# Adding up weighted edge slots by matmuls with the identity instead of a tree of vector adds

## The chip, the cores and the metric

The kernel runs on one core of one Trainium2 chip. The metric is the device time of one execution in microseconds (us); a lower time is better. TensorE multiplies matrices, VectorE (DVE in the rows) and ScalarE (ACT) compute element by element, GpSimd (POOL) issues the indirect gathers here, and SyncE (SP) issues other transfers.

## The reference

The program computes one block of a graph network with 6250 nodes of 256 features: a normalization, an edge-conditioned graph convolution, a linear attention mixer with its feed-forward, and then a mixture of four experts whose gate comes from graph attention (`_L0_ffn_ref`). The change lies in that graph attention. Cut to what matters (`M` nodes, 4 heads by 4 experts, 131072 edges and a loop at each node):

```
a_src = (h * att_src).sum(-1);  a_dst = (h * att_dst).sum(-1)
e = leaky_relu(a_src[src] + a_dst[dst], negative_slope=0.2)
e_max = segment_max(e, dst);  ee = exp(e - e_max[dst])
denom = segment_sum(ee, dst)
alpha = ee / (denom[dst] + 1e-16)
agg = segment_sum(h[src] * alpha[:, :, None], dst) + b_gat
scores = layernorm(agg).reshape(M, HEADS, NUM_EXPERTS).mean(1)
# top 2 of 4 experts, softmax of their scores = the gate g
out = sum over experts of g * (gelu(x @ W1[e] + b1[e]) @ W2[e] + b2[e])
```

## The kernel before

Earlier stages sort the edges by target and write, for each edge, a row of 20 floats (4 attention logits, 16 values) into `erow` in HBM, so that the edges of one node lie one behind the other. They also write the experts' outputs to `eo_dram`. The function `attend_and_combine` is the last stage of the program, and the change lies in it alone.

Nodes lie on the 128 partitions in 49 tiles (`NT`); a group is four tiles (`G`), so there are 12 full groups (`NG`) and a last one of a single tile. Each node takes `K` = 32 slots of edges per round; the number of rounds is read at run time from the largest number of in-edges. Every engine has its own loop over rounds and groups, and semaphores order the engines; the waits inside the loop are counted from the round.

For group i, in the numbering from 0:

- GpSimd gathers, tile by tile, 128 runs of 32 rows (2560 bytes each) into one of two buffers `el` (line 2544), as soon as `weigh` of the group before last has read that buffer (`s_read`).
- VectorE's `scores` (lines 2600 to 2611) adds the shifts, applies the leaky ReLU, takes the new maximum `mn` over the slots, subtracts it into `e` and copies it to `m`. The copy signals `s_sub`.
- ScalarE takes the exponential of `e` (33 slots: 32 edges, and in slot 32 the factor by which the running sums are rescaled) into `pr` (line 2516). It waits until the sums of group i-2, whose buffer of `pr` it takes, are done (`s_sum`).
- VectorE's `weigh` (lines 2618 to 2629) multiplies the values by the weights into `pr`, four instructions for the four tiles, and puts the rescaled running sums into slot 32.
- VectorE's `add_up` (lines 2639 and 2642) adds the 33 slots by halving in five instructions and one more into `sums`.

VectorE's order is `scores(i)`, `add_up(i-1)`, `weigh(i)`. When all rounds are over, VectorE computes the gate `g` from `sums` (lines 2679 to 2736), starting behind the write of `starti` (line 2581); then ScalarE spreads it over diagonals, TensorE multiplies the expert rows with them (line 2563) and GpSimd stores the result. During the rounds SyncE loads 16 blocks of 512 KB of expert rows ahead (line 2504), each behind the `weigh` of a set group.

Of the kernel before, what the change touches and what calls it, by code (L numbers as in the profile page):

```python
# [13 lines left out]
F32 = mybir.dt.float32  # L14
BF16 = mybir.dt.bfloat16
I32 = mybir.dt.int32
ALU = mybir.AluOpType
ACT = mybir.ActivationFunctionType
# [2388 lines left out]
def attend_and_combine(nc, A, M, out):  # L2407
# [2 lines left out]

    K = SLOTS
    EB = 4
    with ExitStack() as ctx:
        def sb(name, shape, dt=F32):
            return ctx.enter_context(nc.sbuf_tensor(name, shape, dt))

        sem = semaphores(nc, ctx)

        el = sb("el", [P, 2, G, K * ROWC])
        start = sb("start5", [P, NT])  # L2420
        end = sb("end5", [P, NT])
        starti = sb("starti5", [P, NT], I32)
        left = sb("left5", [P, NT])
        slot = sb("slot5", [P, K], I32)
        slotf = sb("slotf5", [P, K])
        mask = sb("mask5", [P, NT, K])
        shift = sb("shift5", [P, NT, K, HEADS])
        e = sb("e5", [P, G, K + 1, HEADS])
        mn = sb("mn", [P, G, HEADS])
        pr = sb("pr5", [P, 2, G, K + 1, ROWC])  # L2430
        m = sb("m5", [P, NT, HEADS])
        sums = sb("sums5", [P, NT, ROWC])
        den = sb("den5", [P, NT, HEADS])
# [8 lines left out]
        sel = sb("sel5", [P, NT, NE])  # L2442
        g = sb("g5", [P, NT, NE])
        eo = sb("eo5", [P, EB, G, NE, D])
        ps_c = [ctx.enter_context(nc.psum_tensor(f"ps_c5{b}", [P, G, D], F32)) for b in range(2)]

        spare = shift[:, :, :, :].rearrange("p t k h -> p (t k h)")
# [8 lines left out]
        s_w = sem("s_w5")  # L2456
        s_slot = sem("s_slot5")
        s_round = sem("s_round5")
        s_el = [sem(f"s_el{b}") for b in range(2)]
        s_eo = [sem(f"s_eo{b}") for b in range(EB)]  # L2460
        s_d = sem("s_d5")
        s_dl = sem("s_dl5")
# [1 line left out]
        s_sub = sem("s_sub5")  # L2464
        s_exp = sem("s_exp5")
        s_sum = sem("s_sum5")
        s_read = [sem(f"s_read5{b}") for b in range(2)]
        s_gs = sem("s_gs5")
        s_ge = sem("s_ge5")
        s_gd = sem("s_gd5")  # L2470
# [7 lines left out]
        def accs(i):  # L2478
            return acc[:, i % 4, :, :]

        USES = [NG // 2 + 1, NG // 2]
        READS = [16 * (NG // 2 * G + 1), 16 * (NG // 2 * G)]

        def landed(i):
            return 16 * (NE + i // EB)
# [1 line left out]
        def groups():  # L2487
            return [(i, G if i < NG else 1) for i in range(NG + 1)]
# [6 lines left out]
        with nc.Block() as block:  # L2495
            @block.sync
            def _(sp):
                for t, name in ((bgat, "bgat"), (fg, "fg"), (fb, "fb")):
                    sp.dma_start(t[:, :], A[name].partition_broadcast(P)).then_inc(s_w, 16)
                for i in range(EB):  # L2500
                    for x in range(NE):
                        n = 1 + (i * NE + x) * (NG - 2) // (EB * NE)
                        sp.wait_ge(s_read[n % 2], n // 2 + 2)
                        sp.dma_start(eo[:, i, :, x, :], M["eo_dram"][:, i * G:i * G + G, x, :]).then_inc(s_eo[i], 16)
                for i, T in groups()[EB:]:
                    sp.wait_ge(s_out[i % EB], i // EB)
                    sp.dma_start(eo[:, i % EB, 0:T, :, :], M["eo_dram"][:, i * G:i * G + T, :, :]).then_inc(s_eo[i % EB], 16)

            @block.scalar
            def _(act):  # L2510
                with act.Fori(0, rounds(act)) as turn:
                    for i, T in groups():
                        act.wait_ge(s_sub, turn * (NG + 1) + (i + 1))

                        act.wait_ge(s_sum, turn * (NG + 1) + max(i, 1))
                        nc.scalar.activation(pr[:, i % 2, 0:T, :, HC:ROWC], e[:, 0:T, :, :], ACT.Exp).then_inc(s_exp, 1)
                act.wait_ge(s_gs, 1)
                nc.scalar.activation(g[:, :, :], g[:, :, :], ACT.Exp).then_inc(s_ge, 1)

                def spread(i, T):  # L2520

                    for t in range(T):
                        n = i * G + t
                        if n >= G:
                            act.wait_ge(s_dr2, n - G + 1)
                        for x in range(1, NE):
                            y = nc.scalar.activation(dgm[:, t, x - 1, :], M["ident"][:, :], ACT.Copy, scale=g[:, n, x:x + 1])  # L2527
                        y.then_inc(s_dg, 1)

                act.wait_ge(s_gd, 1)  # L2530
                for i, T in groups():
                    spread(i, T)

            @block.gpsimd
            def _(pool):
                with pool.Fori(0, rounds(pool)) as turn:
                    pool.wait_ge(s_round, turn + 1)
                    pool.sem_inc(s_go, 1)
                    for i, T in groups():
                        b = i % 2  # L2540
                        pool.wait_ge(s_read[b], turn * USES[b] + (i // 2 + 1))
                        pool.sem_inc(s_go, 1)
                        for t in range(T):
                            pool.indirect_dma_start(el[:, b, t, :], None, M["erow"],  # L2544
                                                    bass.IndirectOffsetOnAxis(ap=starti[:, i * G + t:i * G + t + 1], axis=0)).then_inc(s_el[b], 16)

                for i, T in groups():
                    pool.wait_ge(s_out[i % EB], i // EB + 1)
                    rows, p = (T * P, P) if T == G else (LAST, LAST)
                    pool.dma_start(out[i * (G * P):i * (G * P) + rows, :].rearrange("(t p) d -> p t d", p=p), accs(i)[0:p, 0:T, :]).then_inc(s_st[i % 4], 16)  # L2550
                for b in range(4):
                    pool.wait_ge(s_st[b], 16 * ((NG + 4 - b) // 4))

            @block.tensor
            def _(pe):
                for i, T in groups():
                    pe.wait_ge(s_eo[i % EB], landed(i))
                    if i >= 2:
# [10 lines left out]
            def _(dve):  # L2569
# [1 line left out]
                a = M["rows"][:, :, 0:HEADS]  # L2571
                c.done(nc.vector.tensor_copy(start[:, :], M["off"][:, 0:NT]))
                c.done(nc.vector.tensor_copy(left[:, :], M["deg"][:, 0:NT]))
                for b in range(2):
                    dve.sem_inc(s_read[b], 1)
                dve.sem_inc(s_sum, 1)
                c.last()
# [12 lines left out]
                                                   M["adst"][:, :, None, :].broadcast_to([P, NT, K, HEADS]), ALU.add))  # L2590

                def scores(i, T, s, turn):
                    b = i % 2
                    here = slice(i * G, i * G + T)
                    row = el[:, b, 0:T, :].rearrange("p t (k c) -> p t k c", c=ROWC)
                    le = e[:, 0:T, 0:K, :]
                    dve.wait_ge(s_el[b], turn * READS[b] + 16 * (i // 2 * G + T))

                    dve.wait_ge(s_exp, turn * (NG + 1) + (i + 1))
                    s.done(nc.vector.tensor_tensor(le, row[:, :, :, 0:HEADS], shift[:, here, :, :], ALU.add))  # L2600
# [5 lines left out]
                    s.done(nc.vector.tensor_tensor(mn[:, 0:T, :], mn[:, 0:T, :], m[:, here, :], ALU.max))  # L2606
                    s.last()
                    s.done(nc.vector.tensor_tensor(e[:, 0:T, K, :], m[:, here, :], mn[:, 0:T, :], ALU.subtract))
                    s.done(nc.vector.tensor_tensor(le, le, mn[:, 0:T, None, :].broadcast_to([P, T, K, HEADS]), ALU.subtract))  # L2609
                    s.last()  # L2610
                    nc.vector.tensor_copy(m[:, here, :], mn[:, 0:T, :]).then_inc(s_sub, 1)

                def weigh(i, T, s, turn):
                    b = i % 2
                    here = slice(i * G, i * G + T)
                    dve.wait_ge(s_exp, turn * (NG + 1) + (i + 2))
                    for t in range(T):
                        x = nc.vector.tensor_tensor(pr[:, b, t, 0:K, 0:HC].rearrange("p k (h c) -> p k h c", c=NE),  # L2618
                                                    el[:, b, t, :].rearrange("p (k c) -> p k c", c=ROWC)[:, :, HEADS:].rearrange("p k (h c) -> p k h c", c=NE),
                                                    pr[:, b, t, 0:K, HC:ROWC, None].broadcast_to([P, K, HEADS, NE]), ALU.mult)  # L2620
                        if t < T - 1:
                            s.done(x)
                    x.then_inc(s_read[b], 1)
                    scale = pr[:, b, 0:T, K, HC:ROWC]
                    s.done(nc.vector.tensor_tensor(pr[:, b, 0:T, K, 0:HC].rearrange("p t (h c) -> p t h c", c=NE),  # L2625
                                                   sums[:, here, 0:HC].rearrange("p t (h c) -> p t h c", c=NE),
                                                   scale[:, :, :, None].broadcast_to([P, T, HEADS, NE]), ALU.mult))
                    s.last()
                    s.done(nc.vector.tensor_tensor(scale, scale, sums[:, here, HC:ROWC], ALU.mult))

                def add_up(i, T, s, turn):

                    b = i % 2
                    here = slice(i * G, i * G + T)
                    dve.wait_ge(s_read[b], turn * USES[b] + (i // 2 + 2))
                    w = K // 2
                    while w:
                        s.last()
                        s.done(nc.vector.tensor_tensor(pr[:, b, 0:T, 0:w, :], pr[:, b, 0:T, 0:w, :], pr[:, b, 0:T, w:2 * w, :], ALU.add))  # L2639
                        w //= 2  # L2640
                    s.last()
                    nc.vector.tensor_tensor(sums[:, here, :], pr[:, b, 0:T, 0, :], pr[:, b, 0:T, K, :], ALU.add).then_inc(s_sum, 1)

                begin(0)
                c.done(nc.vector.tensor_tensor(den[:, :, :], a, M["adst"][:, :, :], ALU.add))
# [12 lines left out]
                c.last()  # L2658

                with dve.Fori(0, rounds(dve)) as turn:  # L2660
                    s = Steps(dve, s_dl, turn, 5 + 13 * (NG + 1) + NG * (G - 1))
                    shifts(s)
                    dve.wait_ge(s_round, turn + 1)

# [2 lines left out]
                    s.last()  # L2667
                    for i, T in groups():
                        scores(i, T, s, turn)
                        if i:  # L2670
                            add_up(i - 1, G, s, turn)
                        weigh(i, T, s, turn)
                    add_up(NG, 1, s, turn)

                    dve.wait_ge(s_sum, turn * (NG + 1) + (NG + 2))
                    begin(turn + 1)
# [122 lines left out]
```

## Time and profile before

| | |
|---|---|
| median of three runs | 2876.54 us (2869.51 to 2879.32) |
| profiled execution: its time, its span | 2871.14 us, 2869.5 us |
| whole program: PE, DVE, ACT, POOL busy | 72%, 52%, 27%, 60% |
| stage of the rounds, from the first score to the write of `starti` | 2634.67 to 2763.77 us |
| instructions of line 2618 (`weigh`, one for each tile) | 49, so there is one round |
| last stage with TensorE (line 2563) | from 2787.54 us to the end |

The span is the time from the first instruction to the last in the trace of one execution; the time of that execution is 1.6 us longer. Busy shares are means over the whole program, whose stages have different limits, so the stage has to be read by itself.

### The profile page before, as it was taken

How to read it: one execution, taken by the hardware profiler on the slowest of the kernel's cores; microseconds unless marked ns; L12 is line 12 of the kernel's file. 1: busy time of each engine (PE TensorE's matmuls, PEld its weight loads, DVE VectorE, ACT ScalarE, POOL GpSimd, SP SyncE). 2: the span in 40 equal slices, each digit the busy share in tenths (PEclk: the TensorE clock that was granted, in tenths of full speed). 3: DMA queues.
4: the chain of work that ended last, by engine and by line, in shares of the span. 5: the costliest groups of instructions: out<-in, count | busy, mean ns of one | idle time of the engine just before them, and what ended most of it. 6: DMA issues, size and time to landing. Idle time of an engine off the chain costs nothing. (4 is left out here: it accounts for less than half of the span.)

```text
span 2869.5 us, 32601 instructions
## 1 busy us (share of the span) xinstructions
PE 2074.5 (72%) x10560; PEld 1404.4 (49%) x10560; DVE 1504.7 (52%) x3056; ACT 761.3 (27%) x1254; POOL 1712.6 (60%) x1689
## 2 busy tenths in 40 slices
PE   2577787899988899989788499999999960000018
PEld 2344565555555555655466366666666650000016
DVE  7778566556655566665378333333333330004984
ACT  1223344333333333333244211111111110000015
POOL 2544566466656666666255377777777777775411
PEclk9788899999999999999899699999999985555559
DMA  6844456644444444443333422222222221112627
GB/s 205 258 128 138 131 153 198 221 129 131 133 118 129 118 123 137 124 119 110 99 111 105 90 54 54 54 54 54 54 54 54 54 47 17 17 17 65 216 70 328
DMA packets 273392, 320.68 MB, mean 112 GB/s; under 512 B 98529, under 2 KB 228022, under 8 KB 272216
## 3 DMA queue, kind: packets, MB, share of 16 engines
q0 software_dynamic: 68416, 133.35, 19.0%
q1 hardware_dynamic: 160280, 144.68, 16.4%
q10 hardware_dynamic: 44544, 40.69, 4.5%
q8 instruction: 87, 1.43, 0.2%
q14 instruction: 65, 0.53, 0.1%
HBM read 241.24 MB, written 77.32 MB: 111 GB/s over the span
## 5 line engine op out<-in xcount | busy, mean ns | idle before, releaser
L747 POOL DMA_INDIRECT c_xg<-xb_dram,src x784 | 785.9, 1002 | 490.2 <-PE ps_a L787 258.8
L2167 POOL DMA_INDIRECT er<-row_dram,gi x784 | 742.8, 947 | 240.6 <-issue 214.4
L2563 PE MATMUL ps_c<-eo,shift 128*128 128x256 f32 x294 | 68.3, 389 | 444.9 <-ACT shift L2527 441.2
L2222 PE MATMUL ps_em<-zT_all,ew 128*128 128x512 f32 (+1 forms) x832 | 351.7, 575 | 25.8 <-DMA eb_r<-in_eb 25.4
L774 PE MATMUL ps_e<-c_we,c_eaT 64*128 64x256 f32 x1568 | 241.0, 428 | 151.3 <-DVE c_xg L1104 147.5
L2241 PE MATMUL ps_en<-ew,hid 128*128 128x256 f32 x1568 | 347.0, 379 | 0.6 <-DVE deg L2357 0.6
L2241 PEld LDWEIGHTS ps_en<-ew,hid 128*128 128x128 f32 x1568 | 297.5, 190 | 61.0 <-issue 23.2
L2287 ACT ACTIVATE hid<-ps_em,eb 128x512 f32<-128x512 f32 (+1 forms) x208 | 137.3, 663 | 569.0 <-PE ps_em L2222 568.6
L2382 DVE TENSOR_TENSOR eo<-ps_en,eb_r 128x1024 f32<-128x1024 f32 (+1 forms) x52 | 60.5, 1163 | 424.0 <-PE ps_en L2241 424.0
L2563 PEld LDWEIGHTS ps_c<-eo,shift 128*128 128x128 f32 x294 | 56.0, 194 | 456.9 <-issue 449.5
L956 ACT ACTIVATE c_xg<-c_xg 128x1024 f32<-128x1024 f32 x196 | 205.9, 1055 | 256.6 <-DVE c_xg L1104 224.2
L774 PEld LDWEIGHTS ps_e<-c_we,c_eaT 64*128 64x128 f32 x1568 | 150.0, 199 | 233.8 <-issue 193.8
L2222 PEld LDWEIGHTS ps_em<-zT_all,ew 128*128 128x128 f32 x832 | 150.5, 191 | 188.0 <-issue 161.5
L1104 DVE TENSOR_TENSOR c_xg<-ps_e,c_xg 128x1024 f32<-128x1024 f32 x196 | 235.4, 1216 | 6.2 <-DMA c_xg<-xb_dram,src 4.2
L902 PE MATMUL ps_x<-xn 128*128 128x512 f32 (+1 forms) x416 | 188.5, 583 | 10.5 <-ACT xn L1009 4.2
L787 PE MATMUL ps_a<-c_xg,c_inwin 128*64 128x256 f32 x1568 | 193.7, 390 | 0.3
L911 PE MATMUL ps_x<-xn 128*128 128x256 f32 x784 | 184.9, 390 | 0.8 <-ACT xn L1009 0.4
L911 PEld LDWEIGHTS ps_x<-xn 128*128 128x128 f32 x784 | 148.3, 194 | 30.5 <-issue 10.4
L2349 DVE TENSOR_TENSOR hot_lo<-cols,lo 128x2560 bf16<-128x2560 f32 (+1 forms) x52 | 144.7, 2784 | 1.8
L787 PEld LDWEIGHTS ps_a<-c_xg,c_inwin 128*64 128x64 f32 x1568 | 106.7, 138 | 76.7 <-issue 31.8
L2403 DVE TENSOR_SCALAR mosti<-most 128x1 int32<-128x1 f32 x1 | 0.2, 155 | 260.7 <-POOL most L2180 260.7
L902 PEld LDWEIGHTS ps_x<-xn 128*128 128x128 f32 x416 | 70.7, 190 | 82.9 <-issue 75.3
(292 smaller groups left out, 2821.4 us busy)
## 6 DMA issues: line engine op xcount, KB each, us to landing
c_eaT<-in_eaT SPq DMA_DIRECT2D x196, 128.0 KB, 3.7
eo_dram<-eo ACTq DMA_DIRECT2D x48, 512.0 KB, 2.9
eo<-eo_dram SPq DMA_DIRECT2D x8, 2048.0 KB, 12.0
c_xg<-xb_dram,src POOLq DMA_INDIRECT x784
er<-row_dram,gi POOLq DMA_INDIRECT x784
c_xl<-xn_dram SPq DMA_DIRECT2D x24, 512.0 KB, 4.9
c_xm<-xm_dram SPq DMA_DIRECT2D x24, 512.0 KB, 4.4
erow<-c_none ACTq DMA_DIRECT2D x1, 10240.0 KB, 45.2
```

The source lines that it names most:

```text
L747: pool.indirect_dma_start(xg[:, k % NB, b, :], None, M["xb_dram"], bass.IndirectOffsetOnAxis(ap=M["src1"][:, k * B + b:k * B + b + 1], axi ...
L774: t = pe.matmul(ps_e[x][:, b * D:(b + 1) * D], eaT[r * ED:(r + 1) * ED, k % 2, x, j, :], we[r * ED:(r + 1) * ED, :], start=True, stop=True)
L787: t = pe.matmul(ps_a[w * WIN:(w + 1) * WIN, k % 2, 0:D], inwin[:, k % 2, b, :], xg[:, k % NB, b, :], start=(j == 0), stop=(j == WB - 1), t ...
L902: m = pe.matmul(ps[:, 0:w], mw1[:, k, u.c * P:(u.c + 1) * P], y2T[:, k, 0:w], start=(k == 0), stop=(k == KD - 1))
L911: m = pe.matmul(ps[:, t % 2 * D:(t % 2 + 1) * D], hid[:, c, t * P:(t + 1) * P], mw2[:, c, :], start=(c == 0), stop=(c == KH - 1))
L956: nc.scalar.activation(here, here, ACT.Relu).then_inc(s_msg, 1)
L1104: nc.vector.tensor_tensor(here, ps_e[x][:, :], here, ALU.add).then_inc(s_sum, 1)
L2167: pool.indirect_dma_start(er[:, r, b, :], None, M["row_dram"], bass.IndirectOffsetOnAxis(ap=gi[:, r, b:b + 1], axis=0)).then_inc(s_get[r], 16)
L2222: m = pe.matmul(ps_m[n % (KE - 1)][:, 0:w], w1[:, e, k, c * P:(c + 1) * P], xT[:, k, at], start=(k == 0), stop=(k == KD - 1))
L2241: m = pe.matmul(ps_n[b][:, t, :], hid[:, b, c, t * P:(t + 1) * P], w2[:, e, c, :], start=(c == 0), stop=(c == KE - 1))
L2287: nc.scalar.activation(hid[:, b, c, 0:w], ps_m[(u * KE + c) % (KE - 1)][:, 0:w], ACT.Gelu, bias=b1[:, e * KE + c:e * KE + c + 1]).then_inc ...
L2349: nc.vector.tensor_tensor(hot_lo[:, b, 0:n, :], cols[:, None, :].broadcast_to([P, n, P]), lo[:, at][:, :, None].broadcast_to([P, n, P]), A ...
```

## The change

VectorE's `add_up` is left out. TensorE adds up the 33 slots of a group: 33 matmuls with the 128x128 identity as weights and slot k of all four tiles (80 columns) as the moving operand accumulate in PSUM (`ps_s`, two buffers). ScalarE copies the result into `sums` (`keep`), for group i-2 behind the exponential of group i. The exponential now waits for TensorE's sums (`s_sm`). VectorE's order is `scores(i)`, `weigh(i)`. In `scores` the subtraction signals ScalarE, and the copy to `m` stands behind it. The gathered rows have three buffers instead of two; to make room, the mask of the slots lies in the memory of `pr`, where it is needed only ahead of the first group.

```diff
+    EL = 3
...
-        el = sb("el", [P, 2, G, K * ROWC])
+        el = sb("el", [P, EL, G, K * ROWC])
...
-        mask = sb("mask5", [P, NT, K])
...
+        mask = pr[:, :, :, :, :].rearrange("p b t k c -> p (b t k c)")[:, 0:NT * K].rearrange("p (t k) -> p t k", k=K)
...
+        ps_s = [ctx.enter_context(nc.psum_tensor(f"ps_s5{b}", [P, G, ROWC], F32)) for b in range(2)]
...
-        s_el = [sem(f"s_el{b}") for b in range(2)]
+        s_el = [sem(f"s_el{b}") for b in range(EL)]
...
-        s_read = [sem(f"s_read5{b}") for b in range(2)]
+        s_wd = sem("s_wd5")
+        s_sm = sem("s_sm5")
+        s_read = [sem(f"s_read5{b}") for b in range(EL)]
...
-        USES = [NG // 2 + 1, NG // 2]
-        READS = [16 * (NG // 2 * G + 1), 16 * (NG // 2 * G)]
+        USES = [len(range(b, NG + 1, EL)) for b in range(EL)]
+        READS = [16 * sum(G if i < NG else 1 for i in range(b, NG + 1, EL)) for b in range(EL)]
...
-                        sp.wait_ge(s_read[n % 2], n // 2 + 2)
+                        sp.wait_ge(s_read[n % EL], n // EL + 2)
...
+                    def keep(i, T):
...
+                        act.wait_ge(s_sm, turn * (NG + 1) + (i + 2))
+                        nc.scalar.activation(sums[:, i * G:i * G + T, :], ps_s[i % 2][:, 0:T, :], ACT.Copy).then_inc(s_sum, 1)
...
-                        act.wait_ge(s_sum, turn * (NG + 1) + max(i, 1))
+                        act.wait_ge(s_sm, turn * (NG + 1) + max(i, 1))
...
+                        if i >= 2:
+                            keep(i - 2, G)
+                    keep(NG - 1, G)
+                    keep(NG, 1)
...
-                        b = i % 2
-                        pool.wait_ge(s_read[b], turn * USES[b] + (i // 2 + 1))
+                        b = i % EL
+                        pool.wait_ge(s_read[b], turn * USES[b] + (i // EL + 1))
...
+                pe.sem_inc(s_sm, 1)
+                with pe.Fori(0, rounds(pe)) as turn:
+                    for i, T in groups():
+                        b = i % 2
+                        pe.wait_ge(s_wd, turn * (NG + 1) + (i + 1))
+                        pe.wait_ge(s_sum, turn * (NG + 1) + max(i, 1))
+                        for k in range(K + 1):
+                            y = pe.matmul(ps_s[b][:, 0:T, :], M["ident"][:, :], pr[:, b, 0:T, k, :], start=(k == 0), stop=(k == K))
+                        y.then_inc(s_sm, 1)
...
-                for b in range(2):
+                for b in range(EL):
...
-                    b = i % 2
+                    b = i % EL
...
-                    dve.wait_ge(s_el[b], turn * READS[b] + 16 * (i // 2 * G + T))
+                    dve.wait_ge(s_el[b], turn * READS[b] + 16 * (i // EL * G + T))
...
-                    s.done(nc.vector.tensor_tensor(le, le, mn[:, 0:T, None, :].broadcast_to([P, T, K, HEADS]), ALU.subtract))
...
-                    nc.vector.tensor_copy(m[:, here, :], mn[:, 0:T, :]).then_inc(s_sub, 1)
+                    nc.vector.tensor_tensor(le, le, mn[:, 0:T, None, :].broadcast_to([P, T, K, HEADS]), ALU.subtract).then_inc(s_sub, 1)
+                    s.done(nc.vector.tensor_copy(m[:, here, :], mn[:, 0:T, :]))
...
-                    b = i % 2
+                    b, l = i % 2, i % EL
...
-                                                    el[:, b, t, :].rearrange("p (k c) -> p k c", c=ROWC)[:, :, HEADS:].rearrange("p k (h c) -> p k h c", c=NE),
+                                                    el[:, l, t, :].rearrange("p (k c) -> p k c", c=ROWC)[:, :, HEADS:].rearrange("p k (h c) -> p k h c", c=NE),
...
-                    x.then_inc(s_read[b], 1)
+                    x.then_inc(s_read[l], 1)
...
-                    s.done(nc.vector.tensor_tensor(scale, scale, sums[:, here, HC:ROWC], ALU.mult))
...
-                def add_up(i, T, s, turn):
...
-                    b = i % 2
-                    here = slice(i * G, i * G + T)
-                    dve.wait_ge(s_read[b], turn * USES[b] + (i // 2 + 2))
-                    w = K // 2
-                    while w:
-                        s.last()
-                        s.done(nc.vector.tensor_tensor(pr[:, b, 0:T, 0:w, :], pr[:, b, 0:T, 0:w, :], pr[:, b, 0:T, w:2 * w, :], ALU.add))
-                        w //= 2
-                    s.last()
-                    nc.vector.tensor_tensor(sums[:, here, :], pr[:, b, 0:T, 0, :], pr[:, b, 0:T, K, :], ALU.add).then_inc(s_sum, 1)
+                    nc.vector.tensor_tensor(scale, scale, sums[:, here, HC:ROWC], ALU.mult).then_inc(s_wd, 1)
...
-                    s = Steps(dve, s_dl, turn, 5 + 13 * (NG + 1) + NG * (G - 1))
+                    s = Steps(dve, s_dl, turn, 5 + 7 * (NG + 1) + NG * (G - 1))
...
-                        if i:
-                            add_up(i - 1, G, s, turn)
...
-                    add_up(NG, 1, s, turn)
...
```

## Rows read from the trace of the kernel before

**Rows 1.** Windows, the stage (length; busy PE, PEld, DVE, ACT, POOL; clock; DMA share; GB/s)

```profile
2636.00:2765.00 129.00, 0.00 (x0) 0.00 (x0) 122.68 (x246) 8.03 (x13) 48.43 (x42) 0.50 0.54 175
```

**Rows 2.** Chain of waits, one piece (start us, us, what)

```profile
2696.96 1.50 DVE pr L2639
```

**Rows 3.** Timeline, one group (start, us, engine, line, shapes, count, idle before)

```profile
2652.22 0.69 DVE L2600 TENSOR_TENSOR e<-el,shift 128x512 f32<-128x512 f32 x1
...
2654.97 0.17 DVE L2608 TENSOR_TENSOR e<-m,mn 128x16 f32<-128x16 f32 x1
2655.06 0.68 DVE L2609 TENSOR_TENSOR e<-e,mn 128x512 f32<-128x512 f32 x1
...
2655.95 3.51 DVE L2639 TENSOR_TENSOR pr<-pr 128x1280 f32<-128x1280 f32 x5
2655.99 0.64 ACT L2516 ACTIVATE pr<-e 128x528 f32<-128x528 f32 x1 [9.62 <-DVE m L2611]
...
2659.66 2.49 DVE L2618 TENSOR_TENSOR pr<-el,pr 128x512 f32<-128x512 f32 x4
...
2662.48 0.69 DVE L2600 TENSOR_TENSOR e<-el,shift 128x512 f32<-128x512 f32 x1
```

**Rows 4.** Timeline, exponential and `weigh` of the first group

```profile
2638.44 0.64 ACT L2516 ACTIVATE pr<-e 128x528 f32<-128x528 f32 x1 [21.47 <-DVE m L2611]
2639.11 2.50 DVE L2618 TENSOR_TENSOR pr<-el,pr 128x512 f32<-128x512 f32 x4 [0.71 <-ACT pr L2516]
...
2641.96 0.69 DVE L2600 TENSOR_TENSOR e<-el,shift 128x512 f32<-128x512 f32 x1
```

**Rows 5.** Timeline, end of the twelfth `weigh` and end of the stage

```profile
2755.42 0.29 DVE L2600 TENSOR_TENSOR e<-el,shift 128x128 f32<-128x128 f32 x1
...
2763.77 0.19 DVE L2581 TENSOR_SCALAR starti<-start 128x49 int32<-128x49 f32 x1
```

**Rows 6.** Timeline of TensorE, narrow matmuls of earlier stages

```profile
56.43 4.76 PE L268 MATMUL ps_z<-ident,xn 128*128 128x128 f32 x24 [5.68 <-DVEq L318]
...
1465.97 3.43 PE L1923 MATMUL ps_gh<-g_wgat,zT_all 128*128 128x16 f32 x16
1469.24 1.20 PE L1901 MATMUL ps_gn<-g_gb,g_pick 128*128 128x256 f32 x2
...
1480.05 1.04 PE L1913 MATMUL ps_gy<-ident,g_y2n 128*128 128x128 f32 x8
1480.92 1.86 PE L1923 MATMUL ps_gh<-g_wgat,zT_all 128*128 128x16 f32 x16
1482.62 0.68 PE L1901 MATMUL ps_gn<-g_gb,g_pick 128*128 128x256 f32 x2
```

**Rows 7.** Windows for the clock at those matmuls, columns as in rows 1

```profile
1466.00:1468.00 2.00, 2.00 (x12) 2.00 (x11) 1.97 (x2) 0.00 (x0) 2.00 (x1) 0.50 0.00 0
1480.00:1482.00 2.00, 2.00 (x20) 1.95 (x18) 0.71 (x4) 0.87 (x2) 1.55 (x1) 1.00 0.00 0
...
60.00:62.00 2.00, 1.19 (x9) 0.95 (x7) 2.00 (x1) 1.68 (x3) 2.00 (x1) 0.90 1.05 349
64.00:66.00 2.00, 0.00 (x0) 0.00 (x0) 2.00 (x7) 0.00 (x0) 0.00 (x0) 0.50 0.97 332
```

**Rows 8.** Timeline of GpSimd, first and last gather of one group

```profile
2652.70 1.04 POOL L2544 DMA_INDIRECT el<-erow,starti  x1 [4.69 <-DVE pr L2618]
...
2656.87 1.40 POOL L2544 DMA_INDIRECT el<-erow,starti  x1 [0.30 <-issue]
```

**Rows 9.** Windows, one period, columns as in rows 1

```profile
2652.22:2662.48 10.26, 0.00 (x0) 0.00 (x0) 9.88 (x20) 0.64 (x1) 4.65 (x4) 0.50 0.69 230
```

**Rows 10.** Groups by line, ScalarE (busy us, mean ns; idle before)

```profile
L1977 ACT ACTIVATE zT_all<-ps_gy 128x128 f32<-128x128 f32 x2 | 0.5, 278 | 2.7 <-PE ps_gy L1913 2.7
```

**Rows 11.** One line's instructions, TensorE (duration ns min/median/max; first and last start)

```profile
L1923 PEld LDWEIGHTS ps_gh<-g_wgat,zT_all x196: 190/192/338, 1465.8 to 1604.7; 128*128 128x128 f32 x196
L1923 PE MATMUL ps_gh<-g_wgat,zT_all x196: 182/263/376, 1466.0 to 1604.8; 128*128 128x16 f32 x196
```


## The prediction, made before the changed kernel ran

> **What bounds the kernel now.** I read the page's 40 slices first, then the stage by windows, then the chain, then one group of the stage instruction by instruction. The stage that the change touches lies between 2634 and 2764 us. In its 129 us window VectorE is busy 122.68 us, ScalarE 8.03 and TensorE nothing, at a granted clock of 0.50 [rows 1]. The chain of waits runs through VectorE alone there, and the tree of adds is one of its longest pieces [rows 2]. So a us taken off VectorE inside this stage is a us of the program, until something else is later. The following stage starts with work on VectorE that reads all sums, so nothing overlaps the two.
>
> One group of four node tiles takes from one first add (L2600) to the next: 2652.22 to 2662.48, 10.26 us [rows 3]. The reader is to see three parts: scores of the next group from 2652.22 to 2655.95, then `add_up` of the group before from 2655.95 to 2659.66, that is 3.71 us, then `weigh` from 2659.66 to 2662.48, that is 2.82 us. The exponential of ScalarE (0.64 us, started at 2655.99) lies wholly under `add_up`.
>
> **The change, part by part.**
>
> *The adds leave VectorE:* -3.71 us per group.
>
> *The cover of the exponential goes.* `weigh` waits for it, and `add_up` stood between. What that costs uncovered is seen in the first group, where there was no group before to add up: ScalarE starts at 2638.44, VectorE goes on at 2639.11 [rows 4], so 0.67 us, and 0.04 us from VectorE's end to ScalarE's start (2655.95 to 2655.99 in [rows 3]): 0.71 us.
>
> *The copy of the maxima* (L2611) fills the time from the end of L2609 (2655.06 and 0.68, 2655.74) to 2655.95 [rows 3]. It goes behind the signal to ScalarE and lies inside those 0.71 us. -0.21 us.
>
> *The subtraction L2609* now waits for L2608. Before it started at 2655.06, while L2608 ran to 2655.14 [rows 3]; with the gap of some 0.03 us that a wait leaves elsewhere it starts at 2655.17. +0.11 us.
>
> Period after: 10.26 - 3.71 + 0.71 - 0.21 + 0.11 = 7.16 us. The first group has no `add_up` to lose and only gains 0.10, so its `weigh` ends at 2641.86 in place of 2641.96 [rows 4]. Eleven periods follow to the end of the twelfth `weigh`: 2641.86 + 78.76 = 2720.6, where before it was 2755.42 [rows 5]. That is 34.8 us.
>
> *TensorE's 33 matmuls per group,* 128x128 identity against 80 columns. No such matmul is in the trace, but it stands between two that are: the same weight size with 16 columns takes (1482.62 - 1480.92) / 16 = 0.106 us at granted clock 1.00 and (1469.24 - 1465.97) / 16 = 0.204 us at 0.50; with 128 columns it takes (1480.92 - 1480.05) / 8 = 0.109 us at 1.00 [rows 6, 7]. At 0.50 the 24 transposes of 128 columns took 4.76 us, 0.198 us each, with the clock up near the end of them. So the column count hardly matters here and 80 columns cost what both ends cost. A group is 33 x 0.109 = 3.6 us at full clock, at most 33 x 0.204 = 6.7 at half. I take the middle, because the rows show bursts like this one: the clock is 0.90 in the window in which the burst of 24 ends (56.43 and 4.76, 61.19), and 0.50 again from 64 us on, in the pause before the next such burst [rows 6, 7]. Counted so, 24 matmuls in 4.76 us and nine more at 0.109: 5.7 us. All three values are under 7.16 us, so TensorE is hidden inside the stage: `pr` has two buffers, and the sums of group i are wanted only before the exponential of group i+2. From the end of `weigh` i that is 7.16 us of the next period and its 3.63 us of scores, 10.8 us.
>
> *ScalarE's copies,* 128x80 out of PSUM: the nearest row is 0.278 us for 128x128 [rows 10]. They stand behind exponentials on an engine that is idle for over 90% of the stage, and TensorE waits for the copy two groups back, made long before. Nothing, up to the last two.
>
> *The end.* Here the cover is gone. After the twelfth `weigh` (2720.6) TensorE must still do the twelfth group (5.7 us) and the single tile of the thirteenth (33 matmuls, by now at full clock: 3.6 us with 20 columns, as the 16-column row says), ScalarE copies 0.28, and the hand-overs take about 0.1 each, three of them. VectorE's last scores and `weigh` are done earlier. That is 2720.6 + 5.7 + 3.6 + 0.3 + 0.3 = 2730.5, where `starti` is written; before, 2763.77 [rows 5]. Of the 34.8 us 1.5 are given back: 33.3 us. All at full clock gives 2728.4 (35.4 us), all at half 2734.7 (29.1 us).
>
> *Three buffers for the gathered rows.* With the period 7.16 us and two buffers a gather could start only at the end of the `weigh` that empties its buffer, one period ahead of its use. With three it has two periods, 14.3 us. GpSimd issues a group in 2652.70 to 2658.27, 5.57 us [rows 8], under 7.16. The last of the four took 1.40 us, the first 1.04; four of 1.40 with gaps of 0.30 would be 6.8 us, still under the period. The transfers: a period with two loads of expert rows keeps the DMA engines 0.69 of 10.26 us busy, 7.1 us [rows 9], just under 7.16, and not every period has two (16 loads over ten periods). So the queue runs nearly full but does not grow. The first group lands as before. The mask that moves into `pr` is written and read before the first group; nothing.
>
> The sum, against the profiled execution: 2871.14 - 33.3 = 2837.8. That execution was 5.4 us under the median of the three runs, so for the median 2876.54 - 33.3 = 2843.
>
> **Rivals.**
>
> *TensorE stays at its lower level.* For it: in the pause behind such a burst the clock fell to 0.50 [rows 7]. Against it: in that burst the clock did come up before the end, and here the pause is only 1.5 us (7.16 less 5.7). Time: 33 x 0.204 = 6.7 and the hand-overs, about 7.1 us, a hair under the period; the tail costs 4.2 us more: 2876.5 - 29.1 = 2847. By the Trainium skill (TensorE: Matmul & The Clock Gate, HAM oscillation) matmul bursts broken by waits find the array throttled again each time, which speaks against this change; the windows at 60 and 64 us [rows 7] agree for a pause of over 5 us, but none here shows one of 1.5.
>
> *Gathers become the bound.* Rows for one group, with the expert rows, need nearly the whole period of DMA time, and the two kinds share the engines. If the DMAs move no more than the 230 GB/s of the period before [rows 9], with some 2.15 MB per group (four times 128 rows of 2560 B, and 1.6 loads of 0.52 MB), the period is 2.15 / 0.23 = 9.3 us, and the gain shrinks by 11 x 2.2 = 24 us: 2867. Against it: in a period with 230 GB/s the engines stood idle 31% of the time, as they did not have more to do. Halfway, 8.2 us, is 2855.
>
> *TensorE becomes the bound, and the kernel slower.* If weight load and matmul did not overlap, with the identity reloaded 33 times, each pair would cost 0.190 + 0.263 us [rows 11], 33 x 0.453 = 15 us per group. The stage is then 12 x 4.7 us longer than before, with a tail of 30 us: about 2950. It decides against the change from 10.26 / 33 = 0.31 us per matmul. Against it: 0.106 to 0.204 us in rows with the same weights. An access of four pieces of 20 columns per matmul is what no row shows.
>
> **How the numbers follow.** The forecast (2838 to 2847) has 0.68, the lower clock throughout 0.12, late gathers 0.13 (2850 to 2867), a slow TensorE 0.05; 0.02 is left for a wait that takes back all. The median of the runs before is known to some 5 us, and 0.3% is 8.6 us, about what a measurement of this kernel can tell from no change. The range runs from 2835 (all at full clock, and a median nearer to the profiled run) to 2860 (late gathers to beyond their halfway). Faster by over 0.3%: all of the first two and nearly all of the third, 0.92. Within 0.3%: 0.03. Slower: 0.05.
>
> **What would show it.** Line L2600 returns every 7.2 us; `weigh` waits about 0.5 us for the exponential each time, and for nothing on DMA; TensorE shows 429 new matmuls, with its bursts of 3.6 to 6.7 us inside the period; `starti` is written some 10 us behind the twelfth `weigh`; the other stages keep their times, the last one still starting with TensorE at 0.50. I am wrong if L2600 waits for `el`, if the exponential waits for TensorE, or if a matmul takes over 0.2 us.

## The result and the profile after

The changed kernel is slower by some 2%: 2933.58 us median (2926.12 to 2944.7, 8 runs) against 2876.35 us (2868.08 to 2880.68, 8 runs), a ratio of 1.0205 with a 95% interval of 1.0184 to 1.0226. The forecast was 2843 us, so it had the wrong sign. The profiled execution took 2932.42 us, 61.3 us more than the one of before. The stage alone accounts for that: `starti` is written at 2824.85 us in place of 2763.77 [rows 5], 61.1 us later; ahead of the stage the times are the same to within 1 us.

The chain of waits of the kernel after, over the stage (start us, us, what):

```profile
2641.14 0.19 DVE pr L2652
2641.32 0.04 issue
2641.37 183.24 PE ps_s L2576 x858
2824.61 0.02 issue
2824.63 0.20 ACT sums L2519
```

The kernel before had pieces of VectorE here [rows 2]; now there is one piece of TensorE, 183 us long, without a gap. Its count is the second thing to see: 13 groups of 33 matmuls are 429, and the trace has 858.

The same stage as one window, then 20 us of it with VectorE at work and 20 us with VectorE nearly idle (columns as in rows 1), and the costliest lines of the stage (busy us, mean ns of one; idle before):

```profile
2641.40:2824.40 183.00, 183.00 (x858) 183.00 (x858) 72.20 (x153) 9.00 (x24) 40.33 (x37) 0.50 0.35 116
2656.00:2676.00 20.00, 20.00 (x95) 20.00 (x95) 11.64 (x23) 1.37 (x4) 6.13 (x6) 0.50 0.48 160
...
2796.00:2816.00 20.00, 20.00 (x96) 20.00 (x95) 0.94 (x3) 0.68 (x3) 0.00 (x0) 0.50 0.00 1
```

```profile
L2576 PEld LDWEIGHTS ps_s<-pr,ident 128*128 128x128 f32 x858 | 183.1, 333 | 296.6 <-DVE pr L2652 296.6
L2576 PE MATMUL ps_s<-pr,ident 128*128 128x80 f32 x792 | 169.2, 421 | 296.5 <-DVE pr L2652 296.5
...
L2576 PE MATMUL ps_s<-pr,ident 128*128 128x20 f32 x66 | 14.2, 380 | 0.0
```

TensorE is busy in all 183 us, and the granted clock is 0.50 in all of them (1.00 is the full clock). A pair of weight load and matmul comes every 183.24 / 858 = 0.2136 us, with 80 columns (169.2 / 792) as with the 20 of the single tile (14.2 / 66 = 0.215). The pace is the same whether VectorE is busy for 11.64 of 20 us or for 0.94, so the two engines' use of `pr` side by side does not set it. VectorE, busy for 122.68 of 129 us before [rows 1], works 72 of 183.

One group in the timeline of after (columns as in rows 3):

```profile
2673.42 0.69 DVE L2623 TENSOR_TENSOR e<-el,shift 128x512 f32<-128x512 f32 x1
...
2676.38 0.69 DVE L2633 TENSOR_TENSOR e<-e,mn 128x512 f32<-128x512 f32 x1
...
2683.99 0.64 ACT L2525 ACTIVATE pr<-e 128x528 f32<-128x528 f32 x1 [13.31 <-PE ps_s L2576]
2684.54 0.22 ACT L2519 ACTIVATE sums<-ps_s 128x80 f32<-128x80 f32 x1
2684.67 2.50 DVE L2641 TENSOR_TENSOR pr<-el,pr 128x512 f32<-128x512 f32 x4 [7.51 <-ACT pr L2525]
...
2687.42 0.68 DVE L2623 TENSOR_TENSOR e<-el,shift 128x512 f32<-128x512 f32 x1
```

The period is 14.0 us where it was 10.26 [rows 3]. The scores are done at 2677.07, but the exponential starts at 2683.99: it waits for TensorE to free the buffer of `pr`. VectorE has then waited 7.51 us for the exponential. The end of the stage:

```profile
2786.06 0.29 DVE L2623 TENSOR_TENSOR e<-el,shift 128x128 f32<-128x128 f32 x1
...
2824.85 0.19 DVE L2604 TENSOR_SCALAR starti<-start 128x49 int32<-128x49 f32 x1 [26.90 <-ACT sums L2519]
```

The first row is the end of the twelfth `weigh`, the second the write of `starti`: 38.8 us, 26.9 of them idle, where rows 5 have 8.35.

### The profile page after: what moved, and what is told of

Read it like the earlier page. It is cut to its first block and busy times, and to the rows that moved or that the text cites. A ratio compares the mean times of both kernels' runs of the same rounds, so it can differ in the third digit from the quotient of the medians.

```text
span 2930.7 us, 34186 instructions
## 1 busy us (share of the span) xinstructions
PE 2256.3 (77%) x11418; PEld 1586.3 (54%) x11418; DVE 1461.0 (50%) x2978; ACT 763.3 (26%) x1267; POOL 1708.9 (58%) x1689
## 5 line engine op out<-in xcount | busy, mean ns | idle before, releaser
L2576 PE MATMUL ps_s<-pr,ident 128*128 128x80 f32 (+1 forms) x858 | 183.2, 418 | 296.5 <-DVE pr L2652 296.5
L2576 PEld LDWEIGHTS ps_s<-pr,ident 128*128 128x128 f32 x858 | 183.1, 333 | 296.6 <-DVE pr L2652 296.6
```

Of the source, the lines that this page charges most:

```text
L2576: y = pe.matmul(ps_s[b][:, 0:T, :], M["ident"][:, :], pr[:, b, 0:T, k, :], start=(k == 0), stop=(k == K))
```

## Experiments

Theory A, formed from this trace: a float32 matmul is carried out as two pairs of weight load and matmul, and at a clock of 0.50 each pair of this stream costs 0.2136 us; 66 x 0.2136 = 14.1 us per group, over VectorE's 7.2. Rivals: B, a fixed hold per group (hand-over, code); C, the moving operand, in four pieces of 20 columns, is slow to read. The trace of after speaks against C already, as the single tile's operand is one piece of 20 columns and its pairs cost the same. And of the clock: whether anything could hold it up. The diffs are against the changed kernel; line numbers in the rows are those of each run's own kernel. The ratios are against the kernel before on the same chip (2872.12 us median in the first four runs, 2873.48 in the last three); a ratio is estimated with its 95% interval and is not exactly the quotient of the two medians.

**Half of the slots.**

```diff
-                        for k in range(K + 1):
+                        for k in range(0, K + 1, 2):
```

> TensorE adds up only slots 0, 2, ..., 32, 17 of the 33; the other 16 slots are left out of the sums. Theory A (each float32 matmul is carried out as two pairs of weight load and matmul, and each pair costs 0.2135 us while the granted clock stays at 0.50): 34 pairs, 7.26 us per group, 13 groups from 2641.4, the sums end at 2736 in place of 2824.85 us: 2933.6 - 89 = 2845 us, and the clock stays at 0.50. Theory B (a fixed hold per group: a hand-over, a wait of TensorE for the copy of two groups back or a fetch of its code): the group keeps most of its 14.1 us, 2900 to 2930 us. By A alone the step that failed is the count of 33 where there are 66.

Measured: 2839.93 us, ratio 0.9896 (0.9877 to 0.9915). One window of the stage, the waits of `weigh` (us in total, times, longest) and the pairs (duration ns min/median/max, first and last start):

```profile
2680.00:2700.00 20.00, 20.00 (x95) 20.00 (x95) 17.55 (x37) 2.30 (x6) 13.19 (x12) 0.50 0.91 295
```

```profile
DVE pr L2641 <- ACT pr L2525: 7.8, 13, 0.6
```

```profile
L2576 PEld LDWEIGHTS ps_s<-pr,ident x442: 285/333/334, 2643.2 to 2737.2; 128*128 128x128 f32 x148
```

442 pairs are 13 groups of 34. From 2643.2 to 2737.2 that is 0.213 us each, at 0.50, so a group takes 7.25 us, and `weigh` waits 0.6 us for the exponential, which no longer waits for TensorE. B is out: half of the matmuls took half of the time. The low clock alone did little harm here: with 34 pairs per group, near the 33 of the forecast, the kernel is about 32 us faster than before (33.3 were forecast), though it leaves out 16 of the 33 slots.

**Three slots per matmul.**

```diff
-                        for k in range(K + 1):
-                            y = pe.matmul(ps_s[b][:, 0:T, :], M["ident"][:, :], pr[:, b, 0:T, k, :], start=(k == 0), stop=(k == K))
+                        for k in range(0, K + 1, 3):
+                            y = pe.matmul(ps_s[b][:, 0:T, :], M["ident"][:, :], pr[:, b, 0:T, k:k + 3, :].rearrange("p t k c -> p t (k c)"), start=(k == 0), stop=(k + 3 > K))
...
+                def keep(i, T):
+                    dve.wait_ge(s_sm, turn * (NG + 1) + (i + 2))
+                    nc.vector.tensor_reduce(sums[:, i * G:i * G + T, :], ps_s[i % 2][:, 0:T, :].rearrange("p t (k c) -> p t c k", c=ROWC), AX.X, ALU.add).then_inc(s_sum, 1)
...
                         scores(i, T, s, turn)
+                        if i >= 2:
+                            keep(i - 2, G)
                         weigh(i, T, s, turn)
```

> All 33 slots are added, three to a matmul: 11 matmuls of 240 columns, and VectorE adds the three partial sums out of PSUM while it waits for the exponential; ScalarE copies nothing. Theory A (weight loads set the pace): 22 pairs of 240 columns. If the clock comes up (240 columns take some 0.2 us then), 4.4 us per group, VectorE bounds the stage with 7.2 us, 2841 us. If it stays at 0.50, 0.4 us per pair, 8.8 us per group, 2865 us. Theory C (the operand in four pieces sets the pace, by its columns): 0.64 us per pair, 14.1 us per group as before, 2930 us.

Measured: 2833.86 us, ratio 0.9871 (0.9853 to 0.989), the fastest version here that does the whole computation. One period, and the end of the stage, in its timeline, and its windows:

```profile
2699.86 0.69 DVE L2614 TENSOR_TENSOR e<-el,shift 128x512 f32<-128x512 f32 x1
...
2699.92 4.72 PE L2567 MATMUL ps_s<-pr,ident 128*128 128x240 f32 x22 [2.41 <-DVE pr L2648]
...
2703.53 0.40 DVE L2630 TENSOR_REDUCE sums<-ps_s 128x80 f32<-128x240 f32 x1
2703.57 0.64 ACT L2520 ACTIVATE pr<-e 128x528 f32<-128x528 f32 x1 [6.58 <-DVE e L2624]
2704.25 2.50 DVE L2637 TENSOR_TENSOR pr<-el,pr 128x512 f32<-128x512 f32 x4 [0.31 <-ACT pr L2520]
...
2707.08 0.69 DVE L2614 TENSOR_TENSOR e<-el,shift 128x512 f32<-128x512 f32 x1
...
2721.66 0.29 DVE L2614 TENSOR_TENSOR e<-el,shift 128x128 f32<-128x128 f32 x1
...
2729.13 0.19 DVE L2595 TENSOR_SCALAR starti<-start 128x49 int32<-128x49 f32 x1
```

```profile
2640.00:2660.00 20.00, 15.08 (x54) 12.82 (x55) 18.43 (x39) 1.29 (x2) 13.79 (x13) 0.76 0.84 274
2660.00:2680.00 20.00, 16.01 (x65) 13.61 (x65) 18.54 (x40) 1.93 (x3) 12.28 (x11) 0.89 0.90 303
2680.00:2700.00 20.00, 12.60 (x61) 10.81 (x59) 18.51 (x41) 1.93 (x3) 12.39 (x11) 1.00 0.92 310
2700.00:2720.00 20.00, 15.00 (x64) 13.07 (x64) 18.23 (x38) 1.93 (x3) 5.55 (x5) 0.91 0.63 204
```

The 22 pairs per group are what theory A expects. The clock came up, but not for good: it was 0.76 to 1.00 in these windows. At 1.00 TensorE needs 4.72 us per group, with pauses of about 2.5 us between bursts; three of the bursts took 6.4 us. VectorE sets the period, 7.22 us; the extra sum lies in its wait for the exponential, of which 0.31 us is left. A pair of 240 columns takes 4.72 / 22 = 0.215 us at 1.00, where a pair of 80 takes 0.11 (the run with matmuls ahead, below): here the columns do count. C is out: at the same clock the same elements cost 4.72 us in 22 pairs and 66 x 0.11 = 7.3 us in 66. This run changes the number of pairs and the clock together, so it does not say which of the two gave how much.

**Wide matmuls in between, and ahead.**

```diff
                         for k in range(K + 1):
                             y = pe.matmul(ps_s[b][:, 0:T, :], M["ident"][:, :], pr[:, b, 0:T, k, :], start=(k == 0), stop=(k == K))
+                            if k % 11 == 5:
+                                pe.matmul(ps_d[:, :], M["ident"][:, :], M["xn"][:, 0:2, :].rearrange("p t d -> p (t d)"), start=True, stop=True)
```

> The changed kernel, and TensorE has more to do: three matmuls of 512 columns into a PSUM bank that nobody reads stand between the 33 of each group. If wide matmuls in between bring the clock up: 66 x 0.107 + 6 x 0.43 = 9.6 us per group, sums end at about 2767, 2880 us, faster than the changed kernel by 54 us although more work is done. If the clock stays at 0.50 whatever stands between: 14.1 + 6 x 0.86 = 19.3 us per group, 3005 us.

```diff
                 pe.sem_inc(s_sm, 1)
+                for k in range(25):
+                    pe.matmul(ps_d[:, :], M["ident"][:, :], M["xn"][:, 0:2, :].rearrange("p t d -> p (t d)"), start=True, stop=True)
```

> The changed kernel, with 25 matmuls of 512 columns into a PSUM bank that nobody reads, ahead of the first group, while TensorE has nothing else to do. If the clock was low only because nothing had raised it before the first group, it stays at 1.00 through the stage: 66 x 0.107 = 7.1 us per group, just under VectorE's 7.16, 2848 us. If the stream of 80 columns lets it fall back, all but the first group take 14.1 us: 2925 to 2934 us.

Measured between: 2883.9 us, ratio 1.0053 (1.0034 to 1.0071), where the changed kernel has 1.0205: faster with more work. Its `starti` is written at 2775.68 us, 49 us before that of the changed kernel. Measured ahead: four runs, 2850.34, 2852.66, 2928.64 and 2929.83 us; their median (2890.65) describes neither pair. The two short runs alone have a ratio of 0.9936 (0.9911 to 0.996). Windows of the run with matmuls in between, and of the profiled one with matmuls ahead (2850.34 us):

```profile
2680.00:2700.00 20.00, 20.00 (x147) 17.13 (x147) 12.80 (x28) 1.54 (x4) 9.08 (x9) 1.00 0.67 217
```

```profile
2680.00:2700.00 20.00, 20.00 (x181) 20.00 (x181) 17.54 (x39) 2.31 (x6) 12.17 (x12) 1.00 0.93 306
...
2720.00:2740.00 20.00, 20.00 (x151) 20.00 (x150) 3.33 (x13) 0.68 (x3) 0.00 (x0) 0.82 0.00 1
...
2728.00:2730.00 2.00, 2.00 (x21) 2.00 (x19) 0.00 (x0) 0.00 (x0) 0.00 (x0) 1.00 0.00 0
...
2734.00:2736.00 2.00, 2.00 (x11) 2.00 (x11) 0.00 (x0) 0.00 (x0) 0.00 (x0) 0.50 0.00 0
```

With wide matmuls in between the clock is 1.00 from 2660 to 2766 us. With 25 of them ahead, 792 of the same 858 narrow pairs ran at 1.00 (181 in 20 us, 0.11 us each) in the profiled run. It fell to 0.50 only in the last group, the single tile with 20 columns, which TensorE begins near 2730 us; in the run with matmuls in between it fell in that group too. The two longer runs have the time of the changed kernel and no trace. Their mean clock over the whole execution is on record: 0.872 and 0.868, where the two short runs have 0.896 and 0.898 and the changed kernel 0.861 to 0.869. So their clock was most likely low through the stage; when it fell is not shown. Why it held in two runs of four stays open. Neither expectation alone was right: a clock once raised may hold for this stream, but not surely.

**The first halving back on VectorE.**

```diff
-                    nc.vector.tensor_tensor(scale, scale, sums[:, here, HC:ROWC], ALU.mult).then_inc(s_wd, 1)
+                    s.done(nc.vector.tensor_tensor(scale, scale, sums[:, here, HC:ROWC], ALU.mult))
+                    dve.wait_ge(s_read[l], turn * USES[l] + (i // EL + 2))
+                    s.last()
+                    nc.vector.tensor_tensor(pr[:, b, 0:T, 0:K // 2, :], pr[:, b, 0:T, 0:K // 2, :], pr[:, b, 0:T, K // 2:K, :], ALU.add).then_inc(s_wd, 1)
...
-                        for k in range(K + 1):
+                        for k in [*range(K // 2), K]:
```

> VectorE makes the first of its five halvings again (slots 16 to 31 onto 0 to 15, 1.49 us), behind weigh; TensorE adds the 17 slots that are left, all 33 are in the sum. Theory A (two pairs per matmul, 0.2135 us each at a clock of 0.50): 34 pairs, 7.26 us per group, hidden under VectorE's period of 7.2 + 1.5 = 8.7 us; the twelfth group is weighed and halved at 2739, two bursts of 7.3 us follow: sums end at 2754, 10 us before 2763.77, 0.4% faster than before. A theory in which TensorE's group cost is fixed or goes by columns of `pr` read in all has the same 17 of 33, so it gives the same; what this run tells is whether the exponential still waits for TensorE: not by A.

Measured: 2863.75 us, ratio 0.9971 (0.9955 to 0.9987). Two groups of TensorE in the timeline, and the end of the stage:

```profile
2692.06 7.54 PE L2576 MATMUL ps_s<-pr,ident 128*128 128x80 f32 x34 [1.14 <-DVE pr L2655]
...
2700.72 7.55 PE L2576 MATMUL ps_s<-pr,ident 128*128 128x80 f32 x34 [1.12 <-DVE pr L2655]
...
2750.30 0.19 DVE L2604 TENSOR_SCALAR starti<-start 128x49 int32<-128x49 f32 x1 [11.46 <-ACT sums L2519]
```

TensorE waits for VectorE (1.1 us per group), not the reverse; the period is 8.66 us. Eleven periods gain 17.6 us (11 x 1.60); the stage ends 13.5 us earlier than before (10 were expected), as VectorE waits 11.46 us for the two last bursts of TensorE.

**Upper halves of the numbers, as bf16.**

```diff
+        pr16 = pr[:, :, :, :, :].rearrange("p b t k c -> p (b t k c)").bitcast(BF16).rearrange("p (b t k c h) -> p b t k c h", b=2, t=G, k=K + 1, h=2)
...
-                            y = pe.matmul(ps_s[b][:, 0:T, :], M["ident"][:, :], pr[:, b, 0:T, k, :], start=(k == 0), stop=(k == K))
+                            y = pe.matmul(ps_s[b][:, 0:T, :], ident16[:, :], pr16[:, b, 0:T, k, :, 1], start=(k == 0), stop=(k == K))
```

> TensorE reads only the upper halves of the float32 numbers, as bf16, against a bf16 identity; the lower halves are left out of the sums, all else is as in the changed kernel. Theory A: bf16 takes one pair per matmul, 33 in place of 66 per group, and a shorter weight load: at most 33 x 0.107 = 3.5 us per group at either clock; VectorE bounds the stage, 35 us faster than before, 1.2%. Theory C (the pieces of 20 columns, read with a stride, set the pace): 33 to 66 x 0.2 us, 7 to 14 us per group, between 1% faster and 2% slower than before.

Measured: 2831.11 us, ratio 0.9859 (0.9835 to 0.9883). One group, with the ends of the first and of the twelfth `weigh` around it, in the timeline, and a window:

```profile
2635.83 0.69 DVE L2626 TENSOR_TENSOR e<-el,shift 128x512 f32<-128x512 f32 x1
...
2693.27 2.20 PEld L2578 LDWEIGHTS ps_s<-pr,ident 128*128 128x128 bf16 x33 [4.92 <-DVE pr L2655]
2693.27 2.38 PE L2578 MATMUL ps_s<-pr,ident 128*128 128x80 bf16 x33 [4.74 <-DVE pr L2655]
...
2714.74 0.29 DVE L2626 TENSOR_TENSOR e<-el,shift 128x128 f32<-128x128 f32 x1
```

```profile
2680.00:2700.00 20.00, 6.09 (x86) 5.54 (x84) 17.58 (x37) 2.31 (x6) 12.73 (x12) 0.50 0.92 309
```

There are 33 pairs for 33 matmuls, 2.38 us per group at a clock of 0.50, and the four pieces are read with a stride of two elements besides. The pair count follows the type, and C is out a second time. The 33 matmuls still accumulate in the same place in PSUM, so that is not what set 0.2136 us per pair; what within a float32 pair does (its weight load or its matmul) no run separates. VectorE does the same work as in the changed kernel, and TensorE is out of its way: eleven periods take 2714.74 - 2635.83 = 78.9 us, 7.17 each.

**Two buffers for the rows.**

```diff
-    EL = 3
+    EL = 2
```

> Three slots per matmul as in the run before, but the gathered rows are held in two buffers, as in the kernel before. If the third buffer is needed once VectorE sets the period: a gather starts at the end of a weigh and its issue of 5.6 us and a landing of some 3 us must fit in one period of 7.2 us; the period becomes 8.6 to 9 us and the first add waits for `el`, 15 to 20 us slower than with three buffers, 0.6% faster than before. If the rows come in time anyway: the same time as with three, 1.3% faster than before.

Measured: 2845.74 us, ratio 0.9896 (0.9879 to 0.9912), against 0.9871 with three. Its wait of VectorE for the rows (us in total, times, longest), and first adds in its timeline:

```profile
DVE e L2614 <- DMA el<-erow,starti: 16.9, 8, 6.3
```

```profile
2680.78 0.69 DVE L2614 TENSOR_TENSOR e<-el,shift 128x512 f32<-128x512 f32 x1
...
2689.70 0.73 DVE L2614 TENSOR_TENSOR e<-el,shift 128x512 f32<-128x512 f32 x1 [1.70 <-DMA el<-erow,starti]
...
2696.97 0.69 DVE L2614 TENSOR_TENSOR e<-el,shift 128x512 f32<-128x512 f32 x1
```

The first add does wait for `el`, up to 1.70 us beside a period of 8.92, but not in every group: the next period is 7.27. Of the 16.9 us, 6.3 are those of the first group, which every version has; seven later groups wait 10.6 us. The intervals of the two ratios just overlap, so the difference of the times is not clear by itself; the waits say that the third buffer is worth some 0.2 to 0.4% (0.9896 to 0.9871, or 10.6 of 2846 us), less than expected.

## Why the prediction was wrong

*What bounds the kernel before, and VectorE's new period:* right. 7.16 us was forecast; the same VectorE work takes 7.17 us per period where TensorE is out of its way (the run with bf16). What failed is that TensorE would stay out of the way.

*"TensorE's 33 matmuls per group" is the step that failed,* in two terms. First the count. The prediction divided the time of rows 6 by their instruction counts and multiplied by 33 calls. But those 16 instructions with 16 columns are 8 calls (four tiles, two halves of the features): a float32 matmul is two pairs there too, so a call cost 0.212 us at 1.00 and 0.409 at 0.50. That, and not 0.106 to 0.204, was the price to multiply by 33: 7.0 to 13.5 us. The transposes of line 268 in the same rows are one pair per call, and hid it. The program was enough to see it: 49 tiles with three matmuls each are 147 calls on the line that applies the gate (L2563), and the profile counts 294.

Second the clock. "I take the middle, because the rows show bursts like this one": the burst was one of transposes, whose clock rose before its end. This stream stayed at 0.50 for 183 us. A nearer row lay in the trace of before, at the very line that gave the price (columns as in rows 1):

```profile
1596.00:1598.00 2.00, 2.00 (x12) 2.00 (x11) 0.00 (x0) 0.85 (x2) 0.00 (x0) 0.50 0.00 0
1598.00:1600.00 2.00, 1.84 (x9) 1.47 (x9) 0.67 (x5) 0.41 (x2) 0.00 (x0) 0.50 0.00 0
1600.00:1602.00 2.00, 2.00 (x10) 2.00 (x11) 0.17 (x2) 0.08 (x1) 0.00 (x0) 0.50 0.00 0
```

TensorE is busy for 5.84 of these 6 us, and the clock stays at 0.50. So short a stretch could not tell what 183 us would bring, but it spoke against the middle. Either error alone would have left the kernel faster than before: half of the pairs at 0.50 gave 2840 us, and nearly all pairs at 1.00 gave 2850. Together they are 14.1 us per group, twice VectorE's period. Why the clock stayed low for this stream stays open.

The prediction had named its signs of being wrong, and two of them came: the exponential waits for TensorE (13.31 us idle before it), and a matmul takes over 0.2 us. The 858 in place of its 429 matmuls is the count that failed.

*The rival at the lower clock* had the clock right and the count wrong: it priced the group at 7.1 us and the kernel at 2847. By the rule of the Trainium skill that it named (TensorE: Matmul & The Clock Gate, HAM oscillation), it is waits between bursts that leave the array throttled. In the changed kernel there was no wait in 183 us and the clock was low all the same, so waits were not the reason there. With three slots per matmul three bursts behind pauses of 2.4 to 2.5 us took 6.4 us and four behind the same pauses took 4.72; whether the pauses matter there is not settled.

*The rival "TensorE becomes the bound, and the kernel slower"* was given 0.05, and its outcome is what came. Its point of decision holds: over 0.31 us per matmul, and 2 x 0.2136 = 0.427 was measured. Its price (0.453, about 2950 us) was near by luck, for its mechanism did not occur: weight load and matmul overlap, since a load of 0.333 us and a matmul of 0.421 us follow every 0.2136 us.

*The end:* 10 us were forecast from the twelfth `weigh` to `starti`; it is 38.8 us after, with the burst still open at that point and two more of 14 us to come, one of them for a single tile, which costs as much as four. With three slots per matmul it is 7.5 us (2721.66 to 2729.13).

*Gathers:* the term was right, and the rival did not occur. With three buffers the rows came in time at a period of 7.22 us; the DMAs moved 303 to 310 GB/s there, at a share of 0.90 to 0.92, and not the 230 at which the rival held them. With two buffers the rows were late in some groups.

## What to carry to other kernels

Before a price per call is taken from a row, divide the instructions on that line by the calls in the code: float32 matmuls count double here, transposes do not. When work goes to an idle engine, price it at the clock that the nearest stream of the same shape was granted, and ask for the period of that engine next to the one it replaces. With one weight for all, put several slots into each matmul (three were tried, 240 columns) and add up the few partial sums where another engine waits anyway.

## What the runs showed of the hardware

TensorE without a pause for 183 us was left at the lower of its two levels, 1.2 GHz (0.50), with matmuls of 20 and 80 float32 columns. With 240 columns it came to 2.4 GHz for most of the stage (0.76 to 1.00 in windows of 20 us), and with three matmuls of 512 columns in each group it came up and stayed there (1.00) until the last group. After 25 matmuls of 512 columns ahead, the profiled run kept 2.4 GHz through twelve groups of 80 columns and lost it in the group of 20; two other runs of the four took the time of the changed kernel.

A float32 call was two pairs of weight load and matmul, a transpose and a bf16 call one (98 calls and 98 pairs on the line of the transposes, 33 and 33 per group). A narrow float32 pair costs the same with 20 as with 80 columns, 0.215 and 0.214 us at 0.50; at 1.00 a pair took 0.11 us with 80 columns and 0.215 with 240. A bf16 pair of 80 columns took 2.38 / 33 = 0.072 us at 0.50.
